# Adaptive-norm block with latent attention and a routed FFN: another DMA queue order for the first two units, a later turn of unit 0, a float mask, and a re-ordered tail

**Profiler page.** One profiled execution on the slowest core, in us unless ns is written; L12 is line 12 of the kernel. 1 busy time (PEld: TensorE's weight loads), 2 busy tenths in 40 slices (PEclk: granted clock), 3 DMA queues, 4 the chain that ended last, 5 costly groups with the idle time before them and its releaser, 6 DMA issues.

```text
span 446.9 us, 7182 instructions
## 1 busy us (share of the span) xinstructions
PE 395.0 (88%) x2394; PEld 228.5 (51%) x2394; DVE 304.3 (68%) x667; ACT 262.2 (59%) x394; POOL 189.5 (42%) x195
## 2 busy tenths in 40 slices
PE   3897847989999999998999999999978988999786
PEld 2454425445554555555455545555545543575456
DVE  6799893458858857775785778577667850822683
ACT  3276342745476668666766766666644758736370
POOL 3300494635464777469464647555400252012000
PEclk9999995699999999999999999999999999999999
DMA  8179799946842793488169438912940000001001
GB/s 271 65 228 324 208 303 294 279 132 180 263 127 84 221 288 117 124 252 194 72 198 293 136 109 244 229 73 92 296 111 1 0 3 4 1 1 48 0 1 48
DMA packets 26803, 66.07 MB, mean 148 GB/s; under 512 B 2256, under 2 KB 7152, under 8 KB 23568
## 3 DMA queue, kind: packets, MB, share of 16 engines
q1 hardware_dynamic: 24144, 54.41, 39.7%
q10 hardware_dynamic: 2624, 11.21, 9.6%
HBM read 34.94 MB, written 30.41 MB: 146 GB/s over the span
## 4 chain that ended last, share of the span: by engine, by line
PE 58%; DMA 18%; DVE 6%; ACT 5%; issue 5%; POOL 3%; SPq 3%; ACTq 1%; DVEq 0%
PE ps L1261 15%; PE ps L1300 13%; PE ps L1286 12%; DMA operands<-parts 7%; DMA stack<-operands 4%; DMA q_scratch<-stack 4%; PE ps L1379 3%; PE ps L1316 3%; PE ps L1247 3%; PE ps L1265 2%; DMA extra<-in_vmap 2%; DVE pm L899 2%; ACT probs L507 2%; PE ps L1241 2%; SPq L363 1%
## 5 line engine op out<-in xcount | busy, mean ns | idle before, releaser
L899 DVE TENSOR_REDUCE pm<-ps 128x1 f32<-128x512 f32 (+3 forms) x304 | 189.3, 657 | 76.7 <-PE ps L1265 58.9
L507 ACT ACTIVATE probs<-ps 128x1024 f32<-128x1024 f32 (+1 forms) x192 | 151.0, 810 | 95.7 <-PE ps L1286 95.0
L1261 PE MATMUL ps<-stack 96*128 96x512 f32 (+3 forms) x384 | 133.2, 396 | 15.2 <-DMA stack<-operands 5.2
L1286 PE MATMUL ps<-stack 98*128 98x512 f32 (+3 forms) x384 | 114.7, 388 | 1.4 <-ACT probs L507 1.0
L1261 PEld LDWEIGHTS ps<-stack 96*128 96x128 f32 x384 | 69.0, 195 | 77.6 <-issue 64.4
L682 POOL TENSOR_TENSOR rope<-rope,tables 128x512 f32<-128x512 f32 x56 | 70.9, 1277 | 74.0 <-ACT rope L484 73.8
L762 POOL TENSOR_SCALAR_AFFINE_SELECT probs<-probs 128x512 f32<-128x512 f32 x64 | 40.8, 637 | 136.0 <-ACT probs L507 136.0
L1300 PE MATMUL ps<-probs,vu 128*32 128x512 f32 (+3 forms) x768 | 81.8, 498 | 2.5 <-ACT oc L537 2.4
L1286 PEld LDWEIGHTS ps<-stack 98*128 98x128 f32 x384 | 67.1, 197 | 16.4 <-issue 6.9
L484 ACT ACTIVATE rope<-ps,consts 128x512 f32<-128x512 f32 x56 | 37.8, 685 | 18.0 <-PE ps L1241 13.3
L1265 PE MATMUL ps<-maskb,identb 128*128 128x128 bf16 (+2 forms) x176 | 46.4, 263 | 0.0
(11 more groups left out here) (161 smaller groups left out, 356.9 us busy)
## 6 DMA issues: line engine op xcount, KB each, us to landing
operands<-parts SPq DMA_DIRECT2D x32, 512.0 KB, 3.0
stack<-operands SPq DMA_DIRECT2D x20, 768.0 KB, 7.1
stack<-operands ACTq DMA_DIRECT2D x12, 768.0 KB, 7.1
operands<-parts SPq DMA_DIRECT2D x32, 256.0 KB, 3.5
s<-q_scratch SPq DMA_DIRECT2D x21, 256.0 KB, 4.5
q_scratch<-stack SPq DMA_DIRECT2D x4, 1024.0 KB, 9.2
xs<-in_x SPq DMA_DIRECT2D x4, 256.0 KB, 6.7
tables<-in_tables SPq DMA_DIRECT2D x1, 1024.0 KB, 7.1
```

The costliest lines, as they stand in the source:

```text
L507: nc.scalar.activation(probs[:, c % RING, 2 * pair:2 * pair + 2, 0:w], E[pair][:, :, 0:w], ACT.Exp).then_inc(exp_done, 1)
L899: nc.vector.tensor_reduce(pm[v % 2][:, i // 4, i % 4, j:j + heads, part], ps[:, BANK["max", m, v], 0:heads * w].rearrange("p (j n) -> p j ...
L1261: ins = mm(bank[:, j, :], st[0:SR, 0, i // 4, j0 + j, 128 * (i % 4):128 * (i % 4) + 128], st[0:SR, 1, part, j0 + j, 0:w], start=(j == 0), ...
L1286: ins = mm(E[pair][:, n, 0:w], st[0:SR + 2, 1, k // 4, j, 128 * (k % 4):128 * (k % 4) + 128], st[0:SR + 2, 0, q, j, off:512], start=True, ...
```

**Timings so far.**

- profiled execution: 448.6 us
- span on the core: 446.9 us
- PE / DVE / ACT / POOL busy: 395.0 / 304.3 / 262.2 / 189.5 us
- PE busy, granted clock, DMA share in 0 to 20 us: 11.50 us, 1.00, 0.57
- in 40 to 50 us: 8.19 us, 1.00, 0.82
- in 60 to 70 us: 4.14 us, 0.79, 0.98
- in 80 to 90 us: 8.32 us, 0.69, 0.96
- in 160 to 380 us: 206.19 us, 1.00, 0.48
- mean of one mask matmul, 128 columns, bf16 (L1265, x128): 238 ns
- mean of one score matmul of the maxima, 128 columns, fp32r (L1261, x64): 291 ns
- mean of one row maximum (L899, x304): 657 ns

**Computes.**

```
x: (2, 1024, 128), 16 heads of 8 channels, latent width 32
h = layernorm(x) * (1 + ca) + sa
q, k, v = split(h @ c_attn_w.T + c_attn_b)          # per head
q_lat, k_lat, v_lat = q @ q2l.T + b, k @ kv2l.T + b, v @ kv2l.T + b
q_lat, k_lat = rope(q_lat), rope(k_lat)
att = (q_lat @ wqk.T + b) @ k_lat.T * 32**-0.5      # causal
y = softmax(att) @ v_lat  ->  l2o  ->  cproj
x = x + ga * y
h = layernorm(x) * (1 + cb) + sb
scores = h @ w_router; the top half of the tokens of each batch are selected
h = h + sigmoid(score) * (gelu(h @ W1 + b1) @ W2 + b2)   # selected tokens only
x = x + gb * h
```

**Change tried.**

- SyncE's queue: of unit 0, the second staging of queries moves ahead of the wait for the stored blocks and of the loads of unit 1; the stores of blocks 2 and 3 are interleaved with the load of unit 0's queries; of unit 1, queries are staged before the wait for all stores, and the loads of W2 move behind the keys of unit 1.
- The turn of unit 0 moves behind three more tiles of maxima, of the second phase; the list PRE grows from 31 to 35 tiles, and the maxima of unit 1 begin in chunk 2 instead of 3.
- Keys of later units are rounded (k_high) and subtracted (k_low) a step earlier for one half, and k_low goes before the rotation on GpSimd.
- The high part of the shift comes from a second reduction with a fp32r output, instead of a cast of the first.
- The identity and the mask that form the causal diagonal are fp32r instead of bf16.
- In the tail, the table of gelu is loaded by a dummy right behind the last root, routers go in a different order with the first layers, and gelus are interleaved with them.

```diff
-TAIL = [("values", NC - 2), ("x1", 2), ("values", NC - 1), ("sqrt", 0), ("norm", 1), ("z", 2), ("yT", 3), ("x1", 3),
-        ("zT", 2), ("router", 2), ("z", 3), ("f1", 8), ("compare", 1), ("f1", 9), ("f1", 10), ("zT", 3), ("f1", 11),
-        ("router", 3), ("compare", 2), ("gelu", 8), ("res", 2), ("f1", 12), ("gelu", 9), ("f1", 13), ("gelu", 10),
-        ("f1", 14), ("gelu", 11), ("f1", 15), ("res", 3), ("f2", 2), ("gelu", 12), ("gelu", 13), ("gelu", 14),
-        ("gelu", 15), ("weights", 1), ("rank", 1), ("fin", 2), ("f2", 3), ("fin", 3)]
+        ("zT", 2), ("z", 3), ("tanh", 0), ("router", 2), ("f1", 8), ("zT", 3), ("f1", 9), ("compare", 1), ("gelu", 8),
+        ("router", 3), ("f1", 10), ("gelu", 9), ("compare", 2), ("f1", 11), ("gelu", 10), ("res", 2), ("f1", 12),
+        ("gelu", 11), ("f1", 13), ("gelu", 12), ("f1", 14), ("gelu", 13), ("f1", 15), ("gelu", 14), ("res", 3),
+        ("f2", 2), ("gelu", 15), ("weights", 1), ("rank", 1), ("fin", 2), ("f2", 3), ("fin", 3)]
...
-KH_STEP = {5: 1, 7: 0}
-KL_STEP = {6: 1, 8: 0}
-
-NM_PRE = NM_END[0] + 4
-MAX_AT = {0: (0, 2), 1: (3, NC - 1), **{v: (NC * (v - 1) + 1, NC * v - 1) for v in range(2, NU)}}
+KH_STEP = {4: 1, 7: 0}
+KL_STEP = {5: 1, 8: 0}
+
+NM_PRE = NM_END[0] + 8
+MAX_AT = {0: (0, 2), 1: (2, NC - 1), **{v: (NC * (v - 1) + 1, NC * v - 1) for v in range(2, NU)}}
...
-          21: [("wqk", 1, 1)], 22: [("proj", 6, 1), ("proj", 7, 1)], NM_END[0] - 1: [("turn", 0, 0)]}
+          21: [("wqk", 1, 1)], 22: [("proj", 6, 1), ("proj", 7, 1)], NM_END[0] + 2: [("turn", 0, 0)]}
...
-        identb = sb("identb", [128, 128], BF16)
-        maskb = sb("maskb", [128, 128], BF16)
+        identb = sb("identb", [128, 128], F32R)
+        maskb = sb("maskb", [128, 128], F32R)
...
             stage(0, 1, 0)
+            stage(0, 0, 0)
+            load_keys(0, 0)
             sp.wait_ge(q8_out[0], 32)
             load_s8(1)
-            load_keys(0, 0)
-            stage(0, 0, 0)
+            store_q8(2)
             load_first_queries(0, 0)
-            for i in BLOCKS[2:]:
-                store_q8(i)
+            store_q8(3)
+            for half in HALVES:
+                stage(1, 0, half)
+            load_s8(2)
+            sp.wait_ge(q8_out[1], 32)
+            for half in HALVES:
+                load_first_queries(1, half)
+            for half in HALVES:
+                stage(1, 1, half)
+            for half in HALVES:
+                load_keys(1, half)
             for b in range(B):
                 sp.dma_start(w2g[:, b], d["w2"]).then_inc(ffn_in, 16)
-            sp.wait_ge(q8_out[1], 32)
-            for u in range(1, NU):
+            for u in range(2, NU):
                 for half in HALVES:
                     stage(u, 0, half)
                 if u + 1 < NU:
                     load_s8(u + 1)
-                if u == 1:
-                    for half in HALVES:
-                        load_first_queries(u, half)
...
+                elif kind == "tanh":
+                    nc.scalar.activation(warm[:], epsc[:, 0:1], ACT.Gelu_apprx_tanh)
...
                     if t + 2 < NU:
+                        if c in KL_STEP:
+                            k_low(t + 2, KL_STEP[c])
                         if c in ROPE_STEP:
                             rotate(t + 2, *ROPE_STEP[c])
-                        if c in KL_STEP:
-                            k_low(t + 2, KL_STEP[c])
...
-                nc.vector.tensor_copy(nms[:, half, 0], nm[:, half]).then_inc(nm_step, 1)
+                nc.vector.tensor_reduce(nms[:, half, 0].rearrange("p j i -> p i j"), pm[v % 2][:, half], AX.X, ALU.max,
+                                        negate=True).then_inc(nm_step, 1)
```

More of the change, by code:

```diff
@@ L1323, in late @@
                     return
-                if kind in ("gelu", "sqrt"):
+                if kind in ("gelu", "sqrt", "tanh"):
                     return
```

**Forecast.** TensorE was taken to bound the kernel from 160 us on, the SyncE queue chain from 33 to 91 us; 2.5 + 2 + 0.5 + 0.5 - 1 = 4.5 us, plus 1.5 for the clock, gave 6 us: 449.8 us, range 442.5 to 457.5.

**Effect.** Change in run time: +2.0%.

After the change the kernel takes 466.93 us (median of 11 runs, 459.0 to 471.44) against 453.16 us before (10 runs, 449.83 to 466.03). The ratio, over undisturbed runs alone, is 1.0201 with a 95% interval of 1.0106 to 1.0296; in the other executions, the profiled one of after among them, TensorE's clock fell further, which lifts the median of after above the ratio. The profiled execution of after took 467.44 us, near the median. The kernel is slower clear of noise; whether by more than 2% the interval leaves open.

A forecast was written before the change was run, and what follows sets the result against it.

The forecast's parts named there:

- from 160 us on TensorE alone sets the time: After 160 us TensorE, busy 206 of 220 us, was taken as the bound; the winnable time was placed between 33 and 91 us.
- Unit 1's keys should land 6 to 8 us sooner: Start, SyncE queue: earlier stores and queries no longer behind them bring the keys forward, removing TensorE's 2.45 us idle.
- its way to be slower: All the mask's cost exposed and unit 1's projection load late behind two stagings: 462 us; slower was given 0.05.
- The row's wait shrinks by 0.5 us: At unit 0's turn, TensorE's 2.13 us idle for the row was to shrink by perhaps 0.5 us.
- Three tiles fill the idle time before the turn: Before unit 0's turn: tiles fill idle time, but VectorE's maxima set the turn, so about 4 of 5.84 us stay.
- tiles done ahead: Tiles of maxima done before unit 0's turn were to save about 2 us later.
- 4 us idle would still bring it down: TensorE's clock at the start: may still fall; chance 0.35 that it holds, giving 4 to 5 us more, counted as 1.5.
- The mask: 1 us expected: Causal diagonal in fp32r: 291 against 238 ns for 128 columns, at most 9 us over 176, expected cost 1 us.
- the tail's forecast: Gelu table load of 1.28 us leaves the path, but the third f1 no longer fills the gap before zT: 0.5 us net.
- The second reduction was said to cost nothing: Shift's high part: the second reduction was claimed to cost nothing on the path.

**Why the prediction was wrong.**

The prediction was 449.8 us, 1.3% faster; the kernel became 2.0% slower, outside its range of 442.5 to 457.5 us.

**The main cause.** Two parts of the change each cost more than all its gains, which are 2.4 us in the tail. First, rounding and splitting the keys of later units a chunk earlier: alone it made the kernel 2.9% slower (464.95 against 452.03 us, interval 2.5 to 3.4%). It loses 7.0 us over units 1 to 5, about 1.4 us in each, and in the profiled execution 8 us more where the clock fell to 1.2 GHz for most of a stretch in which it had stayed at 2.4 GHz; its four timed runs lie between 463.6 and 466.6 us. Second, the start: the new queue order alone (0.9% slower) or the later turn with earlier maxima alone (1.1%) put the first norm 7.4 and 5.7 us late. They don't add: both together are 6.6 us late. With the key steps put back the whole change still took 461.44 us, with the queue put back 467.1 us, so neither part alone is the loss. Without both, the new tail and the second reduction alone took 0.9943 of the time of before (0.9887 to 0.9999), and the mask alone 0.9999.

**A step that was missing: the key steps.** The prediction gave them no term, because it looked for the change's effect between 33 and 91 us and in the tail, and held that from 160 us on TensorE alone sets the time, at 206 of 220 us busy. But each unit has a place where ScalarE's fixed order hangs on GpSimd. In before the second rounding waited 0.25 us for the rotation of its keys. With the 1.28 us subtraction put ahead of that rotation it waited 2.12 us, the exponentials behind it came late, and TensorE after them. Over the whole kernel ScalarE's roundings waited 5.8 us for GpSimd in before, 16.5 us with the key steps alone and 15.6 us in the whole change. The rounding of before ended at 152.73 us and the exponentials behind it started at 153.28 us: a slack of 0.55 us was there to be read, and an operation of 1.28 us was moved ahead of it. In the kernel before with the key steps, but the rotation kept first on GpSimd, that wait fell to 0.8 us in each unit and the drift stayed at about 1.4 us; there TensorE's wait for VectorE's maxima grew from 2.0 to 5.1 us over five units. The subtraction now followed the rotation on GpSimd at once, and VectorE's cast and subtraction for the shift, 16 columns each, ran beside the two and took 2.50 instead of 1.26 us, so the maxima behind them came late. In both orders another 0.3 to 0.4 us per unit was lost a chunk earlier, where the planning moves one tile of maxima from chunk 5 to chunk 4: the exponentials in front of that place started at 141.12 us in before, 140.83 with the subtraction first and 139.86 with the rotation first, and those behind it at 148.56, 148.61 and 147.68 us. So the move to an earlier chunk costs either way, by ScalarE's wait or by VectorE's; this is read from the traces, and no run takes the tile, the rounding and the subtraction apart.

**"Unit 1's keys should land 6 to 8 us sooner": they did not.** Their load was issued at 84.84 us before and at 85.01 us after. In before, the queue reached the staging of the keys at 72.50 us, 4 us after GpSimd had finished them (68.5 us); that wait in the queue was real. But the new order delayed the keys themselves. It put the load of unit 1's projection operand behind one more staging and a load of keys (issued at 45.02 instead of 42.51 us) and a store right behind it, so it landed near 54 us instead of near 49, and TensorE stood 5.46 instead of 0.94 us for it, as the line of before shows beside that of after (54.13 us):

```profile
49.37 0.73 PE L1241 MATMUL ps<-s,wsplit 96*128 96x512 f32 x2 [0.94 <-DMA s<-q_scratch]
```

The projections, the rotations and the parts of the keys followed 6 us late; GpSimd finished at 74.5 us. This is what the prediction had named as its way to be slower, but it had priced it only in company of the mask's cost, and its chance at 0.05.

**"The row's wait shrinks by 0.5 us": it grew to 7.46 us.** In before, the 16 KB row was issued at 68.08 us, ahead of unit 1's queries (71.35 us), and was there at 73.03 us. After, the turn came 6 us later and the row, issued at 74.10 us, stood behind those queries, issued at 72.05 us, and took 9.94 us. The two are on different queues, ScalarE's and SyncE's; that did not help. The Trainium skill, on the page "DMA: Bandwidth & Descriptors", section "Issuing engines are not separate DMA queues", says that transfers started by different engines run on the same 16 DMA engines and interleave. The trace agrees: after the change the DMA share was 1.01 to 1.02 from 70 to 90 us.

**"Three tiles fill the idle time before the turn": right, and worth nothing.** With the later turn alone TensorE's idle time fell from 5.84 to 3.14 us, and the turn started at 67.38 instead of 67.36 us, since VectorE sets it. The 2 us that the prediction credited for tiles done ahead were lost, with more, where unit 1's maxima now stand in chunk 2: TensorE waited there 8.46 us for keys that come at their own time.

**The clock.** The prediction left open whether 4 us idle would still bring it down, and counted only the chance that it would stay up. With the later turn alone 3.14 us were left idle, and the clock was down all the same, at 0.50 from 70 to 90 us, besides 0.66 from 50 to 60 us, where it was 1.00 before the change. In the whole change, with longer waits, it fell more: 0.64 from 50 to 60 us, 0.66, 0.50 and 0.64 from 70 to 100 us. The question of how the clock might get worse was never priced.

**The mask: 1 us expected, none measured.** Alone it gave a ratio of 0.9999 (0.9941 to 1.0057), although the mean weight load of mask and identity rose from 100 to 205 ns; a cost of 1 us lies within that interval.

**The gains: right in direction, the tail's forecast too small.** From the last norm to the end the tail took 32.0 us in before and 29.6 us in all kernels with the new tail, 2.4 us less, where 0.5 us was forecast: besides the table load of 1.28 us, the gelus now run between the first layers. The second reduction was said to cost nothing; it even starts the turn 1.46 us earlier, but of that nothing is left at the first norm. Tail and shift alone gave a ratio of 0.9943 (0.9887 to 0.9999).

**What to carry to other kernels.**

A TensorE that is 94% busy in a stretch does not shield it from the other engines: before moving an operation in an in-order program, look up in the timeline which instruction of the next engine waits for its neighbours, and by how much; here the slack was 0.55 us, and 1.28 us were moved. Look as well at which operations of the other engines it will then run beside: two small ones of VectorE became 1.24 us longer. A queue order is judged by the first load whose delay holds up the producer of everything behind it, not by the last load that it brings forward. Idle time that is filled ahead of a wait is no gain unless the wait ends sooner.

**What the runs showed of the hardware.**

A cast of 16 columns on VectorE took 0.17 us where it started together with a select on GpSimd (161.71 us), but 1.28 us where it started together with a two-input operation of GpSimd that ran from 64.80 to 66.06 us. The timeline of VectorE in before, at unit 0's shift and at a later one:

```profile
64.58 0.19 DVE L909 TENSOR_REDUCE nm<-pm 128x16 f32<-128x32 f32 x1
64.80 1.28 DVE L912 CAST nms<-nm 128x16 fp32r<-128x16 f32 x1
66.12 1.18 DVE L914 TENSOR_TENSOR nms<-nm,nms 128x16 fp32r<-128x16 f32 x1
...
161.71 0.17 DVE L912 CAST nms<-nm 128x16 fp32r<-128x16 f32 x1
```

After the change the reduction that replaces the cast took 0.19 us at the same place, while the subtraction behind it, with two inputs, still took 1.08 us:

```profile
72.03 0.19 DVE L920 TENSOR_REDUCE nms<-pm 128x16 fp32r<-128x32 f32 x1
72.25 1.08 DVE L923 TENSOR_TENSOR nms<-nm,nms 128x16 fp32r<-128x16 f32 x1
```

The Trainium skill, on the page "SBUF — State Buffer", section "Who interferes with whom", says that VectorE and GpSimd share a pair of ports as an exclusive lock, that casts and two-input operations of VectorE can be blocked by a running GpSimd operation, and that a reduction never is. These rows agree: the slow cast ended with GpSimd's operation, and no reduction was slow. So does the kernel before with the key steps and the rotation first: in unit 1 the cast ran from 150.53 to 151.82 us and the subtraction from 151.85 to 153.06 us, beside two operations of GpSimd that ended at 151.78 and 153.04 us.

The clock fell in places where the kernel before had the same waits and kept it: in unit 5 to 6 it was 1.00 from 330 to 355 us in before and 0.59 with the key steps alone, with the same longest wait of 1.8 us. No run shows what made the difference.
